# Context and query of batches 2 and 3 turned by VectorE from block-wise loads

**Profiler page.** How to read it: one execution, slowest core, us unless ns; L and a number is a source line. 1 busy time by engine, 2 the same in 40 slices (tenths; PEclk the granted TensorE clock), 3 DMA queues, 4 the chain that set the end, 5 groups by cost and what they waited for, 6 DMA issues and landing times.

```text
span 153.4 us, 2772 instructions
## 1 busy us (share of the span) xinstructions
PE 145.3 (95%) x952; PEld 130.8 (85%) x952; DVE 93.4 (61%) x225; ACT 63.8 (42%) x120; POOL 56.3 (37%) x67
## 2 busy tenths in 40 slices
PE   7799899999999999999999999999999999999960
PEld 7574599999888899998888899998888999988960
DVE  1657877747587798537777897365875613141524
ACT  3368599977421118663103057462011165520000
POOL 1127899999819614400144018000163100000101
PEclk9999999999999999999999999999999999999998
DMA  4999998875100055760000344000000110000102
GB/s 143 261 352 363 339 395 268 230 134 150 46 2 0 9 208 163 262 188 1 0 2 0 120 157 136 0 0 0 0 0 0 73 68 0 0 2 4 68 0 68
DMA packets 14416, 16.16 MB, mean 105 GB/s; under 512 B 1732, under 2 KB 9412, under 8 KB 14404
## 3 DMA queue, kind: packets, MB, share of 16 engines
q1 hardware_dynamic: 13876, 15.49, 31.3%
q0 software_dynamic: 528, 0.52, 2.2%
HBM read 12.34 MB, written 3.15 MB: 101 GB/s over the span
## 4 chain that ended last, share of the span: by engine, by line
PE 90%; DMA 3%; DVE 3%; SPq 1%; issue 1%; DVEq 0%
PE down_bank L453 12%; PE down_bank L451 12%; PE down_bank L452 12%; PE up_bank L453 8%; PE up_bank L452 7%; PE up_bank L451 7%; PE down_bank L492 5%; PE lat_bank L451 4%; PE lat_bank L452 4%; PE lat_bank L453 4%; DMA ctx<-in_ctx_dram 3%; PE tok_bank L458 2%; PE ctx_bank L458 1%; PE ctx_bank L453 1%; PE ctx_bank L452 1%; PE ctx_bank L451 1%
## 5 line engine op out<-in xcount | busy, mean ns | idle before, releaser
L451 PE MATMUL down_bank<-down_hi,act_hi 128*128 128x512 f32 (+1 forms) x72 | 27.9, 388 | 0.0
L451 PE MATMUL up_bank<-hT_hi,up_hi 128*128 128x256 f32 x96 | 27.3, 284 | 0.0
L453 PE MATMUL up_bank<-hT_hi,up_lo 128*128 128x256 f32 x96 | 27.2, 283 | 0.0
L452 PE MATMUL up_bank<-hT_lo,up_hi 128*128 128x256 f32 x96 | 27.2, 283 | 0.0
L453 PE MATMUL down_bank<-down_hi,act_lo 128*128 128x512 f32 (+1 forms) x72 | 26.5, 369 | 0.0
L452 PE MATMUL down_bank<-down_lo,act_hi 128*128 128x512 f32 (+1 forms) x72 | 26.4, 367 | 0.0
L1219 POOL TENSOR_TENSOR rstd_x<-rstd_x,neg_half 128x1 f32<-128x1 f32 x16 | 9.3, 602 | 39.2 <-DVE rstd_x L937 33.2
L1219 POOL TENSOR_TENSOR rstd_y<-rstd_y,neg_half 128x1 f32<-128x1 f32 x8 | 4.4, 548 | 45.7 <-DVE rstd_y L937 39.3
L451 PEld LDWEIGHTS up_bank<-hT_hi,up_hi 128*128 128x128 f32 x96 | 18.4, 191 | 0.2
L452 PEld LDWEIGHTS up_bank<-hT_lo,up_hi 128*128 128x128 f32 x96 | 18.4, 191 | 0.1
L453 PEld LDWEIGHTS up_bank<-hT_hi,up_lo 128*128 128x128 f32 x96 | 18.4, 191 | 0.0
(11 more groups left out here) (163 smaller groups left out, 337.7 us busy)
## 6 DMA issues: line engine op xcount, KB each, us to landing
xs<-in_x_dram SPq DMA_DIRECT2D x8, 256.0 KB, 4.1
ctx<-in_ctx_dram SPq DMA_DIRECT2D x8, 256.0 KB, 3.9
raw<-in_L_ffn_up_w_dram SPq DMA_DIRECT2D x4, 512.0 KB, 8.0
raw<-in_L_ffn_down_w_dram SPq DMA_DIRECT2D x4, 512.0 KB, 5.5
out_dram<-xs SPq DMA_DIRECT2D x7, 256.0 KB, 2.1
raw<-in_L_ffn_fc_w_dram SPq DMA_DIRECT2D x2, 512.0 KB, 7.6
raw<-in_ctx_dram SPq DMA_DIRECT2D x16, 64.0 KB, 3.1
q_scratch<-normed SPq DMA_DIRECT2D x4, 256.0 KB, 2.0
```

Source lines behind the costliest of these rows:

```text
L451: pe.matmul(to, a_hi, b_hi, start=begins, stop=False)
L452: pe.matmul(to, a_hi, b_lo, start=False, stop=False)
L453: mm = pe.matmul(to, a_lo, b_hi, start=False, stop=ends)
```

**Old kernel.**

| what | value |
|---|---|
| median of 3 runs | 155.08 us (154.78 to 155.92) |
| the profiled execution | 155.22 us, span 153.4 us |
| granted TensorE clock | 0.996 of full speed |
| TensorE busy (matmul) | 145.3 us, 95% |
| VectorE busy | 93.4 us, 61% |
| ScalarE busy | 63.8 us, 42% |
| GpSimd busy | 56.3 us, 37% |
| TensorE idle in 20 to 46 us | 0.0 us |
| GpSimd busy in 20 to 36 us | 16.0 us of 16.0 |
| DMA share in 20 to 24, 24 to 28, 28 to 32, 32 to 36 us | 1.04, 0.78, 1.04, 0.59 |

**Reference program.**

```python
def xattn(key, value, query):                      # key = value = ctx, query = layernorm(x)
    sim = einsum('ncs,nds->ncd', key, query) * KC ** -0.5
    sim = softmax(sim, axis=1)
    return einsum('ncd,nds->ncs', sim, value)

def ffn(h):                                        # 512 wide, INNER 1024, LAT 256, 8 experts
    routing_weights, _ = top_k(h @ gate_w, 2)
    shared = (relu(h @ up_w) ** 2) @ down_w
    routed = ((h @ fc1_w) @ expert_w^T * sum(routing_weights)) @ fc2_w
    return layernorm(shared + routed) * ln_gamma + ln_beta

x = x + tanh(g_xattn) * xattn(ctx, ctx, layernorm(x))
x = x + tanh(g_ffn) * ffn(layernorm(x))
```

**Change tried.** Pair 1 joins pairs 2 and 3 in their way of turning. Its context is loaded block-wise into `y`, behind `gate` and ahead of the plain `load_ctx(1, b)`; both of its `make_q` move up to behind the lo parts of the first h, ahead of `out_w_lo_part`; its q is written to the scratch and loaded back block-wise into `raw_expert` and `lat`, between the loads of the last three down pieces. TensorE's `transpose_ctx` and `transpose_q` of pair 1 are gone, and the two `turn_q` stand on VectorE ahead of `square_lo_part(0, 1)` and `square_lo_part(0, 2)`.

```diff
+        ctx_blocks_second = y[:].rearrange("p b (c w) -> p b c w", c=BLOCKS)
+        q_blocks_second = [raw_expert[:].rearrange("p (c w) -> p c w", c=BLOCKS),
+                           lat[:].rearrange("p b l -> p (b l)").rearrange("p (c w) -> p c w", c=BLOCKS)]
+
+        def ctx_blocks_of(n, b):
+            return ctx_blocks_second[:, b, :, :] if n == 1 else ctx_blocks[:, b, :, :]
+
+        def q_blocks_of(n, b):
+            return q_blocks_second[b] if n == 1 else q_blocks[:, b, :, :]
...
             def load_q_blocks(n, b):
-                sp.wait_ge(q_written[b], 16 * (n - 1))
+                sp.wait_ge(q_written[b], 16 * n)
+                if n == 1 and b == 0:
+                    sp.wait_ge(expertT_made, 1)
                 for a in range(BLOCKS):
-                    sp.dma_start(q_blocks[quarter(a), b, :, :], blocks_of(q_scratch[b])[a]
+                    sp.dma_start(q_blocks_of(n, b)[quarter(a)], blocks_of(q_scratch[b])[a]
                                  ).then_inc(q_blocks_loaded[b], 16)
...
             for b in range(PAIR):
+                load_ctx_blocks(1, b)
+            for b in range(PAIR):
                 load_ctx(1, b)
             load_piece("down0")
...
-            for j in range(1, UPS):
-                load_piece(f"down{j}")
+            load_piece("down1")
+            write_q(1, 0)
+            load_piece("down2")
+            load_q_blocks(1, 0)
+            write_q(1, 1)
+            load_piece("down3")
+            load_q_blocks(1, 1)
             for b in range(PAIR):
                 load_x(2, b)
...
                 up(g, 0)
-                if is_first(g):
-                    transpose_ctx(n, 0)
                 up(g, 1)
-                if is_first(g):
-                    transpose_ctx(n, 1)
                 up(g, 2)
-                if is_first(g):
-                    transpose_q(n, 0)
                 up(g, 3)
-                if is_first(g):
-                    transpose_q(n, 1)
                 scores(n, 0)
                 latent(g, 0)
...
             def both(g):
                 n = g + 1
-                if is_first(g):
-                    make_q(n, 0)
-                    ctxT_part(n, 0)
-                else:
-                    turn_ctx(n, 0)
+                turn_ctx(n, 0)
                 square_lo_part(g, 0)
-                if is_first(g):
-                    make_q(n, 1)
-                    ctxT_part(n, 1)
-                else:
-                    turn_ctx(n, 1)
-                    turn_q(n, 0)
+                turn_ctx(n, 1)
+                turn_q(n, 0)
                 square_lo_part(g, 1)
-                if is_first(g):
-                    qT_part(n, 0)
-                else:
-                    turn_q(n, 1)
+                turn_q(n, 1)
                 square_lo_part(g, 2)
-                if is_first(g):
-                    qT_part(n, 1)
                 score_max(n, 0)
...
             for a in range(2):
                 hT_lo_half(a)
+            make_q(1, 0)
+            make_q(1, 1)
             out_w_lo_part(0)
             out_w_lo_part(1)
             both(0)
```

More of the change, by code:

```diff
@@ L353, in load_ctx @@
                     sp.wait_ge(v_lo_ready, nth_split(n, b) - PAIR)
-                    if n == PAIR:
-                        sp.wait_ge(ctxT_made, nth(n, b) - PAIR)
                 sp.dma_start(ctx[:, b, :], ctx_in[PAIR * n + b]).then_inc(ctx_loaded[b], 16)
@@ L361, in load_ctx_blocks @@
                     sp.wait_ge(lo_ready["up3"], lo_done("up3"))
-                else:
+                elif n > PAIR:
                     sp.wait_ge(ctxT_ready, nth(n, b) - PAIR)
                 for a in range(BLOCKS):
-                    sp.dma_start(ctx_blocks[quarter(a), b, :, :], blocks_of(ctx_in[PAIR * n + b])[a]
+                    sp.dma_start(ctx_blocks_of(n, b)[quarter(a)], blocks_of(ctx_in[PAIR * n + b])[a]
                                  ).then_inc(ctx_blocks_loaded[b], 16)
@@ L468, in transpose_ctx @@
                 pe.wait_ge(ctx_loaded[b], 16 * (n + 1))
[L470 to L473, removed]
                 transposed(turned_ctx_bank(n, b), ctx[:, b, :], ctxT_made)
@@ L477, in transpose_q @@
                 pe.wait_ge(q_ready, nth(n, b))
-                if not is_first(n):
-                    pe.wait_ge(qT_ready if b else hT_lo_ready, nth(n, b) - 1)
                 transposed(turned_q_bank(n, b), normed[:, b, :], qT_made)
@@ L778, in exponentials @@
                 if not is_first(n):
-                    act.wait_ge(qT_ready, nth(n, PAIR - 1))
                     if b:
@@ L952, in make_q @@
                                   ).then_inc(var_ready["x"], 1)
[L954 to L957, removed]
             def qT_part(n, b):
@@ L965, in turn_blocks @@
             def turn_blocks(to, blocks, loaded, n, b, ready):
-                dve.wait_ge(loaded, 16 * BLOCKS * (n - 1))
+                dve.wait_ge(loaded, 16 * BLOCKS * n)
                 dve.wait_ge(scores_made, nth(n, b) - PAIR)
@@ L971, in turn_ctx @@
             def turn_ctx(n, b):
-                turn_blocks(ctxT[:, b, :, :], ctx_blocks[:, b, :, :], ctx_blocks_loaded[b], n, b, ctxT_ready)
+                turn_blocks(ctxT[:, b, :, :], ctx_blocks_of(n, b), ctx_blocks_loaded[b], n, b, ctxT_ready)
             def turn_q(n, b):
-                turn_blocks(qT[:, b, :, :], q_blocks[:, b, :, :], q_blocks_loaded[b], n, b, qT_ready)
+                turn_blocks(qT[:, b, :, :], q_blocks_of(n, b), q_blocks_loaded[b], n, b, qT_ready)
             def score_max(n, b):
@@ L1027, in make_h @@
                 dve.wait_ge(rstd_ready["x1"], nth(n, b))
-                if is_first(n) or is_second(n):
+                if is_first(n):
                     dve.wait_ge(qT_made, nth(n, b))
@@ L1100, in both @@
                 n = g + 1
-                if is_first(g):
-                    make_q(n, 0)
-                    ctxT_part(n, 0)
-                else:
-                    turn_ctx(n, 0)
-                square_lo_part(g, 0)
-                if is_first(g):
-                    make_q(n, 1)
-                    ctxT_part(n, 1)
-                else:
-                    turn_ctx(n, 1)
-                    turn_q(n, 0)
+                turn_ctx(n, 0)
+                square_lo_part(g, 0)
+                turn_ctx(n, 1)
+                turn_q(n, 0)
                 square_lo_part(g, 1)
-                if is_first(g):
-                    qT_part(n, 0)
-                else:
-                    turn_q(n, 1)
+                turn_q(n, 1)
                 square_lo_part(g, 2)
-                if is_first(g):
-                    qT_part(n, 1)
                 score_max(n, 0)
```

**Effect.** Run time went up by 5.2%.

The kernel took 163.36 us, median of 6 runs (162.81 to 163.87), beside 155.2 us for the kernel before on the same chip: a ratio of 1.0524, 95% interval 1.0495 to 1.0552. That is 8 us slower; the forecast was 155.4 us with a range up to 157.0.

A forecast was written before the change was run, and what follows sets the result against it. Stage 0's TensorE was taken as the bound: 1.76 us of transposes saved, but waits for fc1's lo part and the second q put the latent product 0.4 to 1.9 us later; likeliest 155.4 us, range 153.6 to 157.0 us.

The forecast's parts named there:

- The transposes off TensorE, 1.76 us: Stage 0, TensorE: sixteen transposes removed, four groups of 0.44 us, 1.76 us in all, with nothing added to TensorE.
- fc1's lo part as the next limit: First latent product: fc1's lo part, issued at 26.44 us, lands after 6.8 us at 33.24, leaving 0.28 us of the gain.
- The landing of q: Pair 1's q through DRAM: first write landed at 24.5 us, second near 29, second q's block loads at 32.5 to 34.
- Its own terms: First latent product: second q's landing plus turn and subtraction (0.7 us each) start it at 33.9 to 35.4 us.
- The full DMA engines: DMA engines near full from 20 to 32 us: 1.5 MB added, 0.75 MB pushed behind, can delay fc1; no size given.
- The order on VectorE: VectorE, stage 0: the third square's lo part, needed by the first latent product, stands behind the second q's turn.

**Why the prediction was wrong.**

The main cause of the 8 us: the change puts pair 1's context blocks and the trip of its q through DRAM on SyncE's one in-order queue, in a stage where the DMA engines were near full (a share of 1.04, 0.78 and 1.04 from 20 to 32 us before), so that the q's that TensorE now needs arrive late. The first write alone takes 8.31 us, and the second q can be turned only at 39.19 us. VectorE's in-order program passes this on to a product that does not need that q. In the kernel after, TensorE waits 4.56 us for the first turned q and 2.81 us for a lo part behind the second, and runs the products after them at the lower clock.

**The transposes off TensorE, 1.76 us: right.** They are gone, and nothing took their place. In the kernel after, which started this stage 0.51 us late, TensorE is done with the four up products at 31.66 us (36.22 less the wait of 4.56), about 1.76 - 0.51 = 1.25 us sooner than the same point before, and then waits.

**fc1's lo part as the next limit: the mechanism was right.** The prediction said that GpSimd issues its transfer no earlier than at 26.44 us, so that the first latent product could start no earlier than 33.24 us. With the context half alone (context turned by VectorE from block loads, q by TensorE as before) this is the only wait of TensorE in the stage, 2.83 us for exactly that transfer. Its length was taken from before, 6.8 us; it measured 8.92 us there, and 7.2 us in the kernel after, where it landed near 34.5 us and the q's came later still.

**The landing of q: this step failed, in size.** The prediction had the first q written from about 22 us and landed in DRAM at 24.5 us, and both q's loaded by 32.5 to 34 us. The write was issued at 22.14 us as forecast but landed at 30.45 us: 8.31 us where the prediction had 2.5. The second write took 3.11 us, the loads behind it 1.95, and the second q was turned from 39.19 us. So the first write overran by 5.8 us, which is about the 5.2 to 6.7 us by which the second q came late. So the first latent product, forecast for 33.9 to 35.4 us, started at 40.62 us. The 2.0 us on which the prediction sized its transfers came from the later stages, where the queue is idle. Its own terms, 0.4 to 1.9 us later, gave 155.5 to 157.0 us; the 155.4 us stood just under them.

**The full DMA engines were named but priced in bytes.** The prediction counted 1.5 MB more against 0.75 MB pushed behind, and gave the delay no number. The time of the engines tells more. By the queue's share of the span, the main queue took 31.3% of 153.4 us = 48.0 us of all 16 engines before and 34.2% of 161.8 us = 55.3 us after: 7.3 us more, for 17.06 - 15.49 = 1.57 MB. (These are estimates, as shares over 1 show that the times of packets overlap.) The context half alone adds 33.2% of 155.2 us - 48.0 = 3.5 us for 0.52 MB. The q half alone (q by way of DRAM and VectorE, context by TensorE as before) adds 32.2% of 160.6 us - 48.0 = 3.7 us for 1.05 MB. Around the context blocks, in 16 to 20 us, the engines of the kernel after moved 226 GB/s instead of 349, at a share over 1 both times.

Yet the two halves, with nearly the same engine time, cost 158.03 - 154.94 = 3.1 us and 161.99 - 154.94 = 7.1 us. So engine time is not all; what differs is the chain of write, load, write, load that TensorE waits for. With the q half alone it took 15.36 us, though the DMA share in 24 to 28 us was only 0.39, and in the whole change 17.05 us. The waits for a landing are not all either: with q's block loads reading x and waiting for nothing, and every transfer kept, the kernel took 162.81 us, no different from the change, as the loads then stood in a fuller queue and the last of them took 9.35 us. Taking out either the context blocks or the waits gave back no more than 1.4 us of the 8. Another order in the queue did not help: with q's transfers ahead of the last three down pieces the second q was turned from 33.27 us, and the kernel still took 163.28 us, because ScalarE sat 6.82 us for the down piece behind them.

**The order on VectorE: named, and larger than one place.** The prediction held that the latent product waits for the third square's lo part behind the second turn. With these two swapped the kernel took 159.09 us instead of 163.36, so about 4.3 us, half of the loss, is paid for a q that the waiting product does not use (across two sessions; 1.0247 against 1.0524 as ratios). The prediction did not name the other wait: the first scores stand in TensorE's program ahead of the same latent product and wait for the first q, 4.56 us.

**The clock was left out.** After the wait of 4.56 us the granted clock is 0.5 from 37 to 43 us. The latent products from 40.62 us took 2.78 us instead of 1.54, and the second scores behind them 0.91 instead of 0.81: 1.3 us together, about a sixth of the loss. The first scores were slow too, but that is hidden in the wait of 2.81 us behind them. The Trainium skill, "TensorE: Matmul & The Clock Gate", section "Part 1: The HAM clock gate", has a clock gate with two states, half the pulses when idle and all of them when busy, 1.2 and 2.4 GHz. The granted clock of 0.5 agrees, and so does the spacing of the latent matmuls, 0.22 us instead of 0.12.

The Trainium skill, "Trainium Kernel Development and Optimization", section "Key Constraints", says that transfers issued from SyncE, ScalarE and GpSimd all run on the same 16 DMA engines, so that issuing from several only saves issue time. The trace fits this for the first q write: issued by ScalarE it landed at 29.62 us, and issued by SyncE, in the kernel with only the two VectorE steps swapped, at 29.33 us. Its 5.93 us instead of 8.31 come with a later issue, 23.69 us. The kernel with ScalarE's writes took 162.07 us, about 1% better than the change by ratio, and that gain is not explained. The Trainium skill, "DMA: Bandwidth & Descriptors", section "Queues, rings and completion order", says that each engine takes turns between the queues that have work for it; no run here shows a landing that came sooner by it.

What stays open: no run separates the engines' load from the waits within the change itself. How much of a block load's slowness is due to its 512 B pieces and how much to its 32-partition targets was not tried, nor was a version that both swaps the turn on VectorE and keeps the context on TensorE.

**What to carry to other kernels.**

A transfer added to a stage is priced in time of the DMA engines at the rate of its own shape, and its landing is read from a stage whose queue is as full, never from an idle one; where the DMA share is near 1, expect what stands behind it to come later by about that time. A chain of write and load back holds up an in-order queue even where the engines have room. Moving work from a full TensorE to a near-full DMA queue bought nothing here, however small the queue's part looks on the average over the span (31.3%). In in-order programs, put what waits for the latest transfer behind all that does not need it: that swap alone was worth about 4 us here.

**What the runs showed of the hardware.**

- A 256 KB write to DRAM took 2.0 us with an idle queue, 4.27 us with the context blocks gone from ahead of it, and 8.31 us behind the whole backlog. Issued by ScalarE it took 5.93 us, but from a later issue: it landed at 29.62 us, no sooner than the 29.33 us of a kernel where SyncE issued it.
- The 512 KB accumulating transfer that GpSimd issues took 6.8 us before, 7.2 us after, 8.92 us with the context half alone, and 10.9 us where q's loads waited for nothing and the DMA share was 1.17 from 28 to 36 us.
- The granted clock of TensorE stayed at 1.00 through the idle time from 31.7 to 36 us and fell to 0.5 after it, when TensorE worked again; it was at 0.5 through 41 to 43 us with TensorE fully busy, and back at 1.00 from 44 us.
